# A graph network in nine stages: edge attention's sums and maxima turned whole, and node stages' wide VectorE passes with one operand in PSUM

**Profiler page.** How to read it: one execution, slowest core, us unless ns; L and a number is a source line. 1 busy time by engine, 2 the same in 40 slices (tenths; PEclk the granted TensorE clock), 3 DMA queues, 4 the chain that set the end, 5 groups by cost and what they waited for, 6 DMA issues and landing times. The chain is left out here.

```text
span 4850.4 us, 89795 instructions
## 1 busy us (share of the span) xinstructions
PE 3665.3 (76%) x20057; PEld 2908.7 (60%) x20144; DVE 3499.0 (72%) x12072; ACT 2372.5 (49%) x6479; POOL 3443.0 (71%) x3543
## 2 busy tenths in 40 slices
PE   5666566657777788879997888868888866555998
PEld 3444466655555555545554666658888865555887
DVE  6666566665444788868886777768888866666888
ACT  1111377764444566645554777734444421111788
POOL 6777677767776777757776777567666637775688
PEclk8666899989999999999998999955555556777999
DMA  5555455547776666645554666534333335555566
GB/s 153 151 150 149 127 155 150 154 127 218 210 210 201 195 208 208 203 113 133 134 133 128 202 200 200 181 82 99 94 92 91 89 96 158 157 157 153 187 225 197
DMA packets 465242, 760.00 MB, mean 157 GB/s; under 512 B 130157, under 2 KB 206840, under 8 KB 465084
## 3 DMA queue, kind: packets, MB, share of 16 engines
q1 hardware_dynamic: 351708, 519.78, 32.8%
q0 software_dynamic: 109760, 235.43, 21.0%
q10 hardware_dynamic: 3616, 3.10, 0.2%
HBM read 468.03 MB, written 289.92 MB: 156 GB/s over the span
## 5 line engine op out<-in xcount | busy, mean ns | idle before, releaser
L135 POOL DMA_INDIRECT n_agg<-tmp_agg,all_last_idx x784 | 787.8, 1005 | 283.4 <-issue 238.3
L135 POOL DMA_INDIRECT e_src<-tmp_x,all_src_idx x784 | 740.8, 945 | 286.6 <-issue 233.5
L135 POOL DMA_INDIRECT e_src<-tmp_table,all_src_idx x392 | 390.6, 997 | 228.9 <-issue 181.8
L135 POOL DMA_INDIRECT n_agg<-tmp_att,all_last_idx x392 | 390.9, 997 | 195.6 <-issue 119.2
L514 ACT ACTIVATE n_out<-n_y,n_shift,n_rs 128x128 f32<-128x128 f32 x1176 | 480.7, 481 | 0.0
L135 POOL DMA_INDIRECT e_src<-in_x,all_src_idx x392 | 381.0, 972 | 130.1 <-issue 118.9
L135 POOL DMA_INDIRECT n_peak<-tmp_peak,all_last_idx x392 | 375.4, 958 | 136.8 <-issue 94.7
L2013 PE MATMUL n_ps_t<-all_ident,n_part 128*128 128x128 f32 x784 | 224.6, 382 | 218.9 <-DVE n_part L1972 218.7
L1281 PE MATMUL e_ps_y<-e_basis,e_xT 128*128 128x512 f32 x784 | 354.7, 595 | 0.0
L2013 PEld LDWEIGHTS n_ps_t<-all_ident,n_part 128*128 128x128 f32 x784 | 175.2, 276 | 242.8 <-DVE n_part L1972 199.9
L893 DVE TENSOR_TENSOR_SCAN e_run<-e_gate,e_run,e_ps_h 128x512 f32<-128x512 bf16 x97 | 124.1, 1279 | 238.6 <-PE e_ps_h L938 238.6
(11 more groups left out here) (340 smaller groups left out, 11704.9 us busy)
## 6 DMA issues: line engine op xcount, KB each, us to landing
tmp_x<-n_out SPq DMA_DIRECT2D x294, 256.0 KB
tmp_agg<-e_out SPq DMA_DIRECT2D x196, 256.0 KB
tmp_peak<-e_out SPq DMA_DIRECT2D x98, 512.0 KB, 3.1
n_x<-tmp_x SPq DMA_DIRECT2D x196, 256.0 KB
tmp_table<-n_tab SPq DMA_DIRECT2D x98, 272.0 KB
tmp_att<-e_out SPq DMA_DIRECT2D x98, 272.0 KB
n_own<-tmp_table SPq DMA_DIRECT2D x98, 272.0 KB
e_keep<-tmp_keep SPq DMA_DIRECT2D x196, 128.0 KB
```

What stands on the lines that cost most here:

```text
L135: pool.indirect_dma_start(out[:, k * width:(k + 1) * width], None, table, bass.IndirectOffsetOnAxis(ap=index[:, k:k + 1], axis=0)).then_in ...
```

**Timings so far.**

| stretch, us | stage | PE busy | DVE busy | ACT busy | POOL busy, gathers | a gather, idle | clock |
|---|---|---|---|---|---|---|---|
| 243:364 | edge_sum_rows | 74.41 | 81.58 | 13.73 | 92.04, 96 | 0.959, 0.302 | 0.69 |
| 728:849 | node_mean | 79.65 | 75.27 | 94.16 | 92.66, 94 | 0.986, 0.301 | 0.93 |
| 1213:1334 | edge_max | 93.53 | 59.77 | 52.61 | 91.44, 98 | 0.933, 0.302 | 0.99 |
| 1819:1940 | node_mlp | 99.23 | 102.10 | 80.74 | 91.75, 97 | 0.946, 0.302 | 1.00 |
| 2304:2425 | edge_relations | 118.17 | 108.47 | 63.38 | 91.44, 98 | 0.933, 0.302 | 1.00 |
| 2789:2910 | node_relations | 104.01 | 93.00 | 88.56 | 93.57, 91 | 1.028, 0.301 | 1.00 |
| 3638:3759 | edge_attention | 99.64 | 102.62 | 54.18 | 78.81, 80 | 0.985, 0.527 | 0.56 |
| 4123:4244 | node_attention | 70.95 | 80.06 | 20.17 | 92.67, 93 | 0.996, 0.305 | 0.73 |

**Reference program.**

```python
# layer 0: mean of neighbours, linear, row norm
neigh = segment_sum(x[src], dst) / maximum(deg, 1.0)[:, None]
out = concatenate([x, neigh], -1) @ W.T + b
out = out / maximum(norm(out, axis=-1), 1e-12)
# layer 1: largest edge feature, 0 where a node has no edge, then an MLP
diffs = x[dst] - x[src]
ef = diffs + relu(concatenate([diffs, e_feat], 1) @ W_edge + b_edge)
maxes = segment_max(ef, dst);  maxes = where(isneginf(maxes), 0.0, maxes)
x = x + relu(concatenate([x, maxes], 1) @ W_mlp + b_mlp)
# layer 2: relational sum with deg ** -0.5 as norm
node_repr = relu(agg * norm + h @ loop_weight)
# layer 3: attention with 4 heads of 32, self loops included
alpha = leaky(a_src[src] + a_dst[dst]);  m = segment_max(alpha, dst)
ex = exp(alpha - m[dst]);  denom = segment_sum(ex, dst)
out = segment_sum(h[src] * (ex / denom[dst])[..., None], dst) + bias
# between layers: x = layernorm(x + layer(x))
```

**Patch.** In `edge_attention`, the denominator and the maximum are turned by four whole 128x128 transposes each, into one PSUM bank each, and ScalarE picks each head's first column out of the banks in two strided copies; the two banks exist once, so `back` waits for the `leave` before it. In four node stages, passes of VectorE over 512 elements a partition whose operands were both in SBUF now have one in PSUM: `node_mean` keeps its reciprocal degrees in a PSUM bank, `node_mlp` and `node_relations` compute in place in the bank that TensorE wrote, and `node_attention` writes its 32 weights a partition to PSUM and reads them from there. `node_mlp` blanks nodes without edges with a table of 0 and 1 (`node_has`, kept from `edge_max`) in place of a comparison. In `node_relations`, TensorE's `unpack` moves behind `turn` and `multiply` of its step, and ScalarE's copy of it behind `copy`.

```diff
@@ -690,6 +692,8 @@
...
         def _(dve):
+            dve.tensor_copy(ps_rdeg[:, 0:K * NCH], S["rdeg"][:, :]).then_inc(s_rdeg, 1)
+            dve.wait_ge(s_rdeg, 1)
             dve.wait_ge(s_b, 16)
@@ -704,7 +708,7 @@
...
                                   agg[:, u, :].rearrange("p (k f) -> p k f", k=K),
-                                  columns(S["rdeg"], c).unsqueeze(2).to_broadcast([P, K, F]),
+                                  columns(ps_rdeg, c).unsqueeze(2).to_broadcast([P, K, F]),
                                   ALU.mult).then_inc(s_mean, 1)
@@ -758,7 +762,7 @@
...
         node_rank = r.sb("node_rank", [P, NCH, K])
-        node_has = r.sb("node_has", [P, NCH, K])
+        node_has = S["node_has"]
         first = r.sb("first", [P, NCH], i32)
@@ -1072,7 +1074,7 @@
...
                 if reused(c, 2):
-                    pe.wait_ge(s_up, c - 1)
+                    pe.wait_ge(s_most, c - 1)
                 for k in range(K):
@@ -1156,19 +1158,20 @@
...
                 dve.wait_ge(s_a, c + 1)
-                dve.tensor_tensor(four(up[:, u % 2, :]), four(ps_a[u % 2][:, :]), part(u, 1), ALU.subtract).then_inc(s_up, 1)
+                dve.tensor_tensor(four(ps_a[u % 2][:, :]), four(ps_a[u % 2][:, :]), part(u, 1), ALU.subtract).then_inc(s_up, 1)
 
...
                 dve.wait_ge(s_up, c + 1)
-                dve.tensor_tensor(top[:, u % 2, :], far[:, u % 2, :], up[:, u % 2, :], ALU.max).then_inc(s_top, 1)
+                dve.tensor_tensor(ps_a[u % 2][:, :], far[:, u % 2, :], ps_a[u % 2][:, :], ALU.max).then_inc(s_top, 1)
 
...
                     dve.wait_ge(s_mturned, c - 1)
-                dve.scalar_tensor_tensor(most[:, u % 2, :], top[:, u % 2, :], -BIG / 8, top[:, u % 2, :], ALU.is_gt, ALU.mult).then_inc(s_most, 1)
+                has = S["node_has"][:, bass.ds(c, 1), :].rearrange("p c k -> p (c k)").unsqueeze(2).to_broadcast([P, K, F])
+                dve.tensor_tensor(four(most[:, u % 2, :]), four(ps_a[u % 2][:, :]), has, ALU.mult).then_inc(s_most, 1)
 
@@ -1499,7 +1501,7 @@
...
                 if reused(c, 2):
-                    pe.wait_ge(s_pre, c - 1)
+                    pe.wait_ge(s_y, c - 1)
                 for k in range(K):
@@ -1545,7 +1547,7 @@
...
 
-            run_chunks(pe, (unpack, 11), (turn, 0), (multiply, 1), (turn_out, 7), (table, 8), (project, 9), (pack, 10))
+            run_chunks(pe, (turn, 0), (multiply, 1), (unpack, 11), (turn_out, 7), (table, 8), (project, 9), (pack, 10))
 
@@ -1610,7 +1612,7 @@
...
 
-            run_chunks(act, (deviation, 4), (copy_packed, 11), (copy, 0), (copy_out, 7), (normalise, 6), (copy_table, 8),
+            run_chunks(act, (deviation, 4), (copy, 0), (copy_packed, 11), (copy_out, 7), (normalise, 6), (copy_table, 8),
                        (copy_packT, 10))
@@ -1625,7 +1627,7 @@
...
                     f = slice(k * F, (k + 1) * F)
-                    ins = dve.scalar_tensor_tensor(pre[:, u % 2, f], agg[:, u, f], S["rroot"][:, bass.ds(c * K + k, 1)], ps_o[u % 2][:, f], ALU.mult, ALU.add)
+                    ins = dve.scalar_tensor_tensor(ps_o[u % 2][:, f], agg[:, u, f], S["rroot"][:, bass.ds(c * K + k, 1)], ps_o[u % 2][:, f], ALU.mult, ALU.add)
                 ins.then_inc(s_pre, 1)
@@ -1636,7 +1638,7 @@
...
                     dve.wait_ge(s_out, c - SLOTS + 1)
-                dve.scalar_tensor_tensor(y[:, u, :], pre[:, u % 2, :], 0.0, x[:, u, :], ALU.max, ALU.add).then_inc(s_y, 1)
+                dve.scalar_tensor_tensor(y[:, u, :], ps_o[u % 2][:, :], 0.0, x[:, u, :], ALU.max, ALU.add).then_inc(s_y, 1)
 
@@ -1706,7 +1708,8 @@
...
         ps_o = [r.ps(f"o{i}") for i in range(2)]
-        ps_d = [r.ps(f"d{i}") for i in range(2)]
+        ps_d = r.ps("d")
+        ps_t = r.ps("t")
         s_gate = r.sems("gate")
@@ -1831,11 +1834,12 @@
...
                     pe.transpose(ps_o[u % 2][:, k * F:(k + 1) * F], cols[:, k, :], S["ident"][:, :])
-                cols = [t.rearrange("f (p k) -> f k p", k=K) for t in (den[:, u, :], top[:, u, 1:CH + 1])]
-                for k in range(K):
-                    for j in range(2):
-                        at = (2 * k + j) * H
-                        ins = pe.matmul(ps_d[u % 2][:, at:at + H], cols[j][:, k, :], S["head_first"][:, :], start=True, stop=True)
+                if reused(c, 1):
+                    pe.wait_ge(s_out, c)
+                for bank, t in ((ps_d, den[:, u, :]), (ps_t, top[:, u, 1:CH + 1])):
+                    cols = t.rearrange("f (p k) -> f k p", k=K)
+                    for k in range(K):
+                        ins = pe.transpose(bank[:, k * F:(k + 1) * F], cols[:, k, :], S["ident"][:, :])
                 ins.then_inc(s_back, 1)
@@ -1866,8 +1870,10 @@
...
                 act.activation(row[:, :, 0:F], ps_o[u % 2][:, :].rearrange("p (k f) -> p k f", k=K), ACT.Copy)
-                act.activation(row[:, :, F:W3], ps_d[u % 2][:, 0:K * 2 * H].rearrange("p (k f) -> p k f", k=K),
-                               ACT.Copy).then_inc(s_out, 1)
+                for j, bank in enumerate((ps_d, ps_t)):
+                    ins = act.activation(row[:, :, F + j * H:F + (j + 1) * H],
+                                         bank[:, :].rearrange("p (k h c) -> p k h c", k=K, h=H)[:, :, :, 0], ACT.Copy)
+                ins.then_inc(s_out, 1)
 
@@ -1882,10 +1888,10 @@
...
         ex = r.sb("ex", [P, 2, 2, K * H])
-        wgt = r.sb("wgt", [P, 2, 2, K * H])
         part = r.sb("part", [P, 2, 2, CH])
...
         ps_t = [r.ps(f"t{i}") for i in range(2)]
+        ps_w = [r.ps(f"w{i}") for i in range(2)]
         s_bias = r.sem("bias")
@@ -1962,13 +1968,13 @@
...
                 for j in range(2):
-                    ins = dve.tensor_tensor(wgt[:, v, j, :], ex[:, v, j, :], flat, ALU.mult)
+                    ins = dve.tensor_tensor(ps_w[v][:, j * K * H:(j + 1) * K * H], ex[:, v, j, :], flat, ALU.mult)
                 ins.then_inc(s_wgt, 1)
...
                 for j, rows_ in ((0, agg), (1, own)):
-                    w4 = wgt[:, v, j, :].rearrange("p (k h) -> p k h", k=K).unsqueeze(3).to_broadcast([P, K, H, HC])
+                    w4 = ps_w[v][:, j * K * H:(j + 1) * K * H].rearrange("p (k h) -> p k h", k=K).unsqueeze(3).to_broadcast([P, K, H, HC])
                     ins = dve.tensor_tensor(part[:, v, j, :].rearrange("p (k h c) -> p k h c", k=K, h=H),
@@ -2330,7 +2336,8 @@
...
              "rdeg": r.sb("rdeg", [P, K * NCH]), "rroot": r.sb("rroot", [P, K * NCH]),
-             "has": r.sb("has", [HI, LO]), "base": r.sb("base", [1, NCH], i32), "rank4": r.sb("rank4", [P, NCH], i32),
+             "has": r.sb("has", [HI, LO]), "node_has": r.sb("node_has", [P, NCH, K]),
+             "base": r.sb("base", [1, NCH], i32), "rank4": r.sb("rank4", [P, NCH], i32),
              "row1": r.sb("row1", [P, NCH]), "slot": r.sb("slot", [P, NCH, 2 * K, K], bf16),
...
              "hi": r.sb("hi", [P, NP // P]), "lo": r.sb("lo", [P, NP // P]),
```

More of the change, by code:

```diff
@@ L568, in node_mean @@
         ps_o = [r.ps(f"o{i}") for i in range(2)]
+        ps_rdeg = r.ps("rdeg")
         s_w = r.sem("w")
@@ L575, in node_mean @@
         s_mean = r.sem("mean")
+        s_rdeg = r.sem("rdeg")
         s_turned = r.sem("turned")
@@ L990, in node_mlp @@
         xT = r.sb("xT", [P, 4, CH])
-        up = r.sb("up", [P, 2, CH])
         far = r.sb("far", [P, 2, CH])
-        top = r.sb("top", [P, 2, CH])
         most = r.sb("most", [P, 2, CH])
@@ L1378, in node_relations @@
         xT = r.sb("xT", [P, 2, CH])
-        pre = r.sb("pre", [P, 2, CH])
         y = r.sb("y", [P, SLOTS, CH])
```

**Predicted.** Edge attention was taken as bound by a loop between TensorE and ScalarE, the node stages as paced by gathers. Sum: 4869 - 80 (edge attention) - 20 (node stages) - 3 (later unpack) = about 4766 us, range 4715 to 4815.

**Effect.** New time over old: 0.9673, so faster.

The changed kernel takes 4708.1 us (median of 4 runs, 4695.4 to 4711.8) against 4867.6 us before: 0.9673 of the time, 95% interval 0.9639 to 0.9708, or 159 us less. The profiled executions lie 145 us apart (spans 4850.4 and 4705.3 us).

The account below looks back on a forecast made before the run.

Parts of the forecast that it names:

- the largest term: edge_attention: whole transposes cut the TensorE-ScalarE loop from 7.6 us a chunk, VectorE takes over at 6.8; about 80 us.
- the operands in PSUM: Four node stages: VectorE passes with both operands in SBUF may lengthen gathers; 20 us counted for avoiding them.
- the later `unpack`: node_relations: takes away a TensorE wait where GpSimd sets the pace; about 3 us, in the tail of the stage.
- the loop of about 5.5 us: edge_attention: what TensorE's loop with ScalarE falls to per chunk, below VectorE's estimated 6.8 us.
- at most 21 had been allowed: Node stages: if passes with both operands in SBUF lengthen gathers, 392 gathers give back at most 21 and 25 us.
- The doubt: node_mlp, with three passes over two SBUF operands, shows only 0.946 us a gather, so their tie to longer gathers is doubtful.

**Why the prediction missed.**

The time was forecast at 4766 us, range 4715 to 4815, and came to 4708 us: the direction and the largest term were right, the gain was 159 us where 103 were forecast. Of the other two terms the operands in PSUM were sized 31 us too small (20 forecast, 51 measured), and the later `unpack` 25 us (3 forecast, 28 measured), the latter for a wrong reason.

**Main cause of the outcome: the whole transposes in `edge_attention`, right in mechanism and size.** The forecast was that the eight small products of TensorE (4.7 us a chunk) kept a loop of TensorE and ScalarE at 7.6 us a chunk, that eight transposes (2.1 us) would let VectorE take over at 6.8 us, and that this was worth 80 us. With this part alone the kernel took 4787.4 us against 4872.0, 84.5 us less, and in the changed kernel VectorE is busy 115.94 of 121 us at 90/5 = 18 chunks, 6.7 us a chunk, and waits 0.4 us in 400. TensorE's busy time fell from 6.2 to 74.94/17.8 = 4.2 us a chunk with this part alone, 2.0 us and not the 2.6 of the single times, which overlap; 7.6 - 2.0 = 5.6 us agrees with the loop of about 5.5 us that was forecast. With the maximum alone taken by products again, the stage stayed at 690.9 us (691.8 in the changed kernel) although TensorE was busy 93.71 us for 72.07: VectorE's floor, and not TensorE's work or clock, is what the stage now stands on. GpSimd looks full there too (93.58 us busy and 90 times 0.30 us idle), but it follows: in 400 us VectorE waits for a gather once, for 0.4 us, and one gather a chunk takes some 1.49 us in place of 0.94.

**The step that failed in its mechanism: "the later `unpack` takes away a wait of TensorE where GpSimd sets the pace: about 3 us".** Put back in the changed kernel, the old order cost 28 us (4736.3 against 4708.1) and 34 us in the stage's trace (591.4 against 557.5 us). In `node_relations` TensorE set the pace, and the wait was on its path: 0.71 us in each step of 5.35 us. The profile of before had it. In 121 us TensorE was busy 104.01 us and stood 121/5.35 = 23 times 0.71 = 16 us before the unpack, 120 us together: it was full. Two rows of that trace show the wait, the first TensorE's timeline, the second its waits between 2690 and 2990 us (40.4 us in 300):

```profile
2855.67 0.39 PE L1546 MATMUL n_ps_c<-all_ident,n_packT 16*128 16x16 f32 x2 [0.71 <-ACT n_packT L1605]
```

```profile
PE n_ps_c L1546 <- ACT n_packT L1605: 40.4, 55, 0.8
```

I took GpSimd for the pacer because it showed no wait except its fixed 0.30 us and its gathers were long (1.028 us). But it was stretched: with the unpack first and unheld gathers of 0.933 us, the last gather started 30 us earlier than before (3093.9 against 3124.5) and the stage was as long (591.4 against 594.5 us). That the held gathers had been stretched to just the pace of the other engines' step is read from the traces; it was not tried on its own. The changed kernel with the relu pass between two SBUF tiles again fits it: its step was 5.0 us, close to the 4.94 us of four unheld gathers, and the same pass left them at 0.933 to 0.946 us.

**The term that was most too small: 20 us for the operands in PSUM in all four node stages; it measured 51 us.** The kernel with the attention part alone took 4787.4 us (4786.2 to 4790.7), and with the node stages' operands as well, but the old order of `unpack`, 4736.3 us (4725.5 to 4747.5). The mechanism, that a pass with both operands in SBUF lengthens gathers, was held to be doubtful, and was confirmed: in one execution each, two extra passes of that kind in `edge_max` made the stage 27 us longer, and the same passes with one operand in PSUM added nothing. The traces of before and after give 14 us in `node_mean` (at most 21 had been allowed) and 20 us in `node_attention` (at most 25), 34 us together, and the gathers there fell to 0.933 us. The doubt came from `node_mlp`, whose gathers took only 0.946 us in the trace of before despite three such passes. That was the timing of one execution, as far as the traces show: a gather is held only when it starts inside such a pass, and another execution of the same code of that stage showed 1.000 us and 21 us more. What the change gives in `node_mlp` stays open: its gathers span 493.5 and 514.7 us with the old code, and 502.6 to 511.5 us with the new in the traces of six kernels; one pass there, which makes `n_far`, was left with two SBUF operands. In `node_relations` the PSUM operand gives at most 4 us: with that pass back in SBUF the kernel took 4707.5 us.

Together: the kernels in order, each one part further, took 4872.0, 4787.4, 4736.3 and 4708.1 us (medians), which makes 84.5 + 51.1 + 28.2 us. Of the 51 us, some 17 are not found in the 14 and 20 us of `node_mean` and `node_attention`; they lie in stages whose length varies from execution to execution and in the runs' own spread, and their place stays open. Between the profiled executions of before and after the difference is only 145 us; that of before (4852.1 us) was at the fast end of its runs (4847.6 to 4876.1 us), which fits its short `node_mlp`.

**What to carry to other kernels.**

An engine without waits need not set the pace: add up the busy time and the waits of each other engine in the stretch, and an engine whose sum fills it can be the pacer, with its wait on the path. An engine whose instructions are lengthened may only be following. An operation that opens an engine's step and needs another engine's answer to the step's last operation costs the whole round trip; here two pieces of independent work between them hid it. Before a pipeline stage's figure is used as counter-evidence, look at where the two operations fall in time against each other: a collision that depends on phase can be absent from one trace and cost 20 us in the next.

**What the runs showed of the hardware.**

A gather that GpSimd starts while VectorE is in a pass over two SBUF operands is lengthened: 0.94 us became 1.37 us (starting 0.55 us before the pass's end), 1.29 us (0.48 us) and, within the second of two extra passes, 1.34 us. The rest of the pass was thus waited for, less some 0.1 us. A gather that was already running when such a pass began kept its length (1311.66 us, 0.95 us long, with the pass from 1312.18 us on). This was seen with products of two tiles and with the two-operation form with a scalar alike. The Trainium skill, page "SBUF — State Buffer", section "Who interferes with whom", states that a VectorE instruction with two SBUF inputs contends with a GpSimd instruction that reads SBUF; the traces agree for these gathers, whose stage grew by 27 us with two such passes a chunk and by none with one operand in PSUM.

Passes over 512 fp32 elements were not faster with one operand in PSUM: the product that makes `n_mean` took 693 ns before and 686 ns after, the relu pass 680 and 677 ns. The gain therefore lies on GpSimd's side.

A product of a 128x128 tile with a 128x4 table cost TensorE more than a whole transpose of such a tile. In the changed kernel with the maximum taken by products again, both stand in one stage at one granted clock (0.50): 392 products are 784 records of 354 ns, 181.1 us, and 392 transposes of the denominator 392 records of 417 ns, 102.9 us.

```profile
L1845 PE MATMUL e_ps_t<-all_head_first,e_top 128*128 128x4 f32 x784 | 181.1, 354 | 0.0
...
L1843 PE MATMUL e_ps_d<-all_ident,e_den 128*128 128x128 f32 x392 | 102.9, 417 | 0.3 <-ACT e_out L1879 0.3
```
